# Cross attention over rows and columns: which queue moves x into the sums and stores the results

**Profiler page.** How to read it: one execution, slowest core, us unless ns; L and a number is a source line. 1 busy time by engine, 2 the same in 40 slices (tenths; PEclk the granted TensorE clock), 3 DMA queues, 4 the chain that set the end, 5 groups by cost and what they waited for, 6 DMA issues and landing times.

```text
span 3912.9 us, 68607 instructions
## 1 busy us (share of the span) xinstructions
PE 3854.7 (99%) x27588; PEld 3551.4 (91%) x27588; DVE 2088.1 (53%) x3220; ACT 1117.3 (29%) x1827; POOL 593.3 (15%) x492
## 2 busy tenths in 40 slices
PE   8999999999999999999999999999999999998899
PEld 7888999989999899998999999998999989997798
DVE  2247544674446744466444754457544674446644
ACT  2245211451114511154111631126211352114200
POOL 0025000340004300061000700016000340004100
PEclk9999999999999999999999999999999999999899
DMA  6546699867997589975999759996599866997399
GB/s 183 168 119 204 183 315 319 243 213 223 308 304 241 182 256 307 299 255 164 274 303 323 236 154 285 313 330 200 163 302 326 269 211 198 316 313 254 93 300 273
DMA packets 1002374, 970.70 MB, mean 248 GB/s; under 512 B 55760, under 2 KB 822352, under 8 KB 1002064
## 3 DMA queue, kind: packets, MB, share of 16 engines
q1 hardware_dynamic: 928672, 893.44, 76.8%
q10 hardware_dynamic: 73392, 72.88, 6.1%
HBM read 634.76 MB, written 331.35 MB: 247 GB/s over the span
## 4 chain that ended last, share of the span: by engine, by line
PE 96%; DMA 1%; ACT 1%; POOL 1%; DVE 0%; SPq 0%; issue 0%; POOLq 0%; DVEq 0%; ACTq 0%
PE ps L385 40%; PE ps L467 34%; PE ps L393 11%; PE ps L421 3%; PE ps L432 3%; PE ps L457 2%; PE ps L447 2%; PE ps L475 1%; DMA ring_a<-values 1%; POOL e_row L838 0%; POOL e_col L838 0%; DMA values<-v_out 0%; ACT ring_a L576 0%; ACT e_row L596 0%; ACT ring_a L581 0%
## 5 line engine op out<-in xcount | busy, mean ns | idle before, releaser
L385 PE MATMUL ps<-w_hi,x_hi 128*128 128x512 f32 x1712 | 689.4, 403 | 15.3 <-DVE x_lo L668 15.3
L678 DVE COPY v_out<-ps 128x512 f32<-128x512 f32 x288 | 198.5, 689 | 906.1 <-PE ps L385 704.7
L385 PE MATMUL ps<-w_hi,x_lo 128*128 128x512 f32 x1712 | 673.4, 393 | 0.0
L385 PE MATMUL ps<-w_lo,x_hi 128*128 128x512 f32 x1712 | 671.5, 392 | 0.0
L544 ACT ACTIVATE v_out<-ps 128x512 f32<-128x512 f32 x288 | 171.2, 595 | 1545.7 <-PE ps L385 927.8
L752 DVE SCALAR_TENSOR_TENSOR sums<-ps,gamma_bv,sums 128x384 f32<-128x384 f32 x768 | 460.7, 615 | 281.1 <-PE ps L467 281.1
L749 DVE TENSOR_TENSOR sums<-ps,sums 128x384 f32<-128x384 f32 x768 | 420.5, 556 | 279.5 <-PE ps L467 276.3
L467 PE MATMUL ps<-e_row,ring_a 96*128 96x96 f32 x4096 | 489.6, 279 | 4.1 <-DMA ring_a<-values 2.4
L467 PEld LDWEIGHTS ps<-e_row,ring_a 96*128 96x128 f32 x4096 | 480.5, 196 | 5.5 <-DMA ring_a<-values 3.3
L467 PE MATMUL ps<-e_col,ring_a 96*128 96x96 f32 x4096 | 475.9, 275 | 0.0
L467 PEld LDWEIGHTS ps<-e_col,ring_a 96*128 96x128 f32 x4096 | 468.4, 192 | 0.6
(11 more groups left out here) (71 smaller groups left out, 5547.6 us busy)
## 6 DMA issues: line engine op xcount, KB each, us to landing
ring_a<-values SPq DMA_DIRECT2D x1024, 192.0 KB, 6.3
values<-v_out SPq DMA_DIRECT2D x576, 256.0 KB, 4.0
sums<-x_dram SPq DMA_DIRECT2D x384, 384.0 KB, 7.5
out_dram<-sums SPq DMA_DIRECT2D x384, 384.0 KB, 5.7
ring_b<-values SPq DMA_DIRECT2D x512, 192.0 KB, 6.4
x_in<-x_dram ACTq DMA_DIRECT2D x139, 512.0 KB, 7.5
x_in<-x_dram SPq DMA_DIRECT2D x75, 512.0 KB, 4.6
ring_a<-x_dram SPq DMA_DIRECT2D x74, 512.0 KB, 4.8
```

The lines of the kernel that those rows point to most:

```text
L385: mm = nc.tensor.matmul(ps[:, V_BANK + t, 0:C], v[p][:, k, t * P:(t + 1) * P], w[:, k, :], start=(i == 0), stop=(i == V_STEPS - 1))
L678: nc.vector.tensor_copy(v_out[1][:, :], ps[:, V_BANK + 1, 0:C]).then_inc(v_kept[1], 1)
```

**Starting point.**

| what | us |
|---|---|
| median of three runs | 3919.61 |
| the profiled execution's own time | 3915.46 |
| its span in the trace | 3912.9 |
| TensorE busy | 3854.7 (99%) |
| VectorE busy | 2088.1 (53%) |
| ScalarE busy | 1117.3 (29%) |
| GpSimd busy | 593.3 (15%) |

**Computes.**

```python
q = jnp.einsum('oc,bchw->bohw', Wq, x) + bq[None, :, None, None]   # 64 channels
k = jnp.einsum('oc,bchw->bohw', Wk, x) + bk[None, :, None, None]   # 64 channels
v = jnp.einsum('oc,bchw->bohw', Wv, x) + bv[None, :, None, None]   # 512 channels
e_h = jnp.einsum('bchw,bcgw->bhwg', q, k)
e_h = jnp.where(eye[None], NEG_INF, e_h)
e_w = jnp.einsum('bchw,bchv->bhwv', q, k)
attn = jax.nn.softmax(jnp.concatenate([e_h, e_w], axis=-1), axis=-1)
a_h = attn[..., :H]
a_w = attn[..., H:]
out_h = jnp.einsum('bcgw,bhwg->bchw', v, a_h)
out_w = jnp.einsum('bchv,bhwv->bchw', v, a_w)
return gamma[0] * (out_h + out_w) + x
```

**Modification.** The loads of x into `sums` and the stores of the results that SyncE issued within the passes are issued by ScalarE now, at the same units of its own program. Ahead of them ScalarE does its work for the block that is due at that unit. SyncE keeps the y loads outside of the passes and the last store of each image. ScalarE waits for the units before a store to be kept (`att_kept`) and, ahead of a load, for the store that used the same rows (`out_stored`).

```diff
--- before.py
+++ after.py
@@ -226,6 +226,17 @@
                          x[b].rearrange("(t p) h w -> p t (h w)", p=P)[:, :, i * BP:(i + 1) * BP]
                          ).then_inc(x_loaded[slot(n)], 16)
 
+
+        def load_y(eng, b, ct, r):
+            eng.dma_start(sum_of(b, ct)[:, r * YR:(r + 1) * YR, :],
+                          x[b, ct * P:(ct + 1) * P, r * YR:(r + 1) * YR, :]
+                          ).then_inc(y_loaded[(b + ct) % 2], 16)
+
+        def store_y(eng, b, ct, r):
+            eng.wait_ge(att_kept, b * UNITS + ct * 2 * NU + NU + (r + 1) * (YR // R))
+            eng.dma_start(out[b, ct * P:(ct + 1) * P, r * YR:(r + 1) * YR, :],
+                          sum_of(b, ct)[:, r * YR:(r + 1) * YR, :]).then_inc(out_stored[r], 16)
+
         block_ = ctx.enter_context(nc.Block())
 
         @block_.sync
@@ -274,16 +285,6 @@
                 else:
                     src = v[:, u * R:(u + 1) * R, :]
                 sp.dma_start(ring(s), src).then_inc(v_in[s], 16)
-
-            def load_y(b, ct, r):
-                sp.dma_start(sum_of(b, ct)[:, r * YR:(r + 1) * YR, :],
-                             x[b, ct * P:(ct + 1) * P, r * YR:(r + 1) * YR, :]
-                             ).then_inc(y_loaded[(b + ct) % 2], 16)
-
-            def store_y(b, ct, r):
-                sp.wait_ge(att_kept, b * UNITS + ct * 2 * NU + NU + (r + 1) * (YR // R))
-                sp.dma_start(out[b, ct * P:(ct + 1) * P, r * YR:(r + 1) * YR, :],
-                             sum_of(b, ct)[:, r * YR:(r + 1) * YR, :]).then_inc(out_stored[r], 16)
 
             sp.dma_start(wv_raw, wv_t.rearrange("(t p) o -> p t o", p=P)).then_inc(params_in, 16)
             sp.dma_start(wkq_raw, wkq_t.rearrange("(t p) o -> p t o", p=P)).then_inc(params_in, 16)
@@ -300,7 +301,7 @@
                 if n == 3:
                     sp.wait_ge(lo_split, 2)
                 if 3 <= n < 3 + NY:
-                    load_y(0, 0, n - 3)
+                    load_y(sp, 0, 0, n - 3)
 
             for b in range(B):
                 more = b + 1 < B
@@ -319,7 +320,7 @@
 
                     for r in range(NY):
                         landed(b - 1, CT - 1, r)
-                        load_y(b, 0, r)
+                        load_y(sp, b, 0, r)
                 block(0)
                 for t in range(2):
                     sp.wait_ge(v_stored[t], (b + 1) * NB * 16)
@@ -331,7 +332,7 @@
                 for i in range(1, PASS_FIRST):
                     block(i)
                     for r in range(2 * i - 2, min(2 * i, NY)):
-                        load_y(b, 1, r)
+                        load_y(sp, b, 1, r)
                 if more:
 
                     sp.wait_ge(v_mm[1], next_n + PASS_FIRST)
@@ -344,20 +345,13 @@
                     if k + AHEAD < UNITS:
                         load_values(first + k + AHEAD)
                     r, rest = divmod(u, YR // R)
-                    if rest == 0 and rows and r:
-                        store_y(b, ct, r - 1)
-                    if rest == 0 and not rows and ct and r == 0:
-                        store_y(b, ct - 1, NY - 1)
-                    if rest == 1 and not rows and 0 < ct < CT - 1:
-                        landed(b, ct - 1, r)
-                        load_y(b, ct + 1, r)
                     if rest == 1 and not rows and more and ct == CT - 1 and 0 < r <= KQ_PIECES:
                         load_kq(b + 1, r - 1)
                     if more:
                         for i in blocks_before(k - 2):
                             store_values(next_n + i)
                             store_kq(next_n + i)
-                store_y(b, CT - 1, NY - 1)
+                store_y(sp, b, CT - 1, NY - 1)
             for r in range(NY):
                 landed(B - 1, CT - 1, r)
             for t in range(2):
@@ -642,8 +636,19 @@
                     keep_cols(b, c)
                     if c in NORM_AT:
                         beside(NORM_FIRST + NORM_AT.index(c))
-                for i in range(PASS_FIRST, NB):
-                    beside(i)
+                for k in range(UNITS):
+                    ct, u = divmod(k, 2 * NU)
+                    rows, u = divmod(u, NU)
+                    r, rest = divmod(u, YR // R)
+                    for i in blocks_before(k):
+                        beside(i)
+                    if rest == 0 and rows and r:
+                        store_y(act, b, ct, r - 1)
+                    if rest == 0 and not rows and ct and r == 0:
+                        store_y(act, b, ct - 1, NY - 1)
+                    if rest == 1 and not rows and 0 < ct < CT - 1:
+                        act.wait_ge(out_stored[r], (b * CT + ct) * 16)
+                        load_y(act, b, ct + 1, r)
 
         @block_.vector
         def _(dve):
```

**Outcome.** New time over old: 1.0232, so slower.

The changed kernel takes 4014.64 us in the median of four runs, against 3921.89 us for the kernel before beside it: a ratio of 1.0232, with a 95% interval of 1.0204 to 1.0259. That is 93 us slower, and outside the range that was given.

The account below looks back on a forecast made before the run. The prediction took TensorE to bound the kernel. From 3919.6 us it took off 3 us for the last image's waits for values and added nothing for a late x: 3917 us, range 3890 to 3965.

Parts of the forecast that it names:

- the term for a late x: Column passes of the middle channel groups: split some 4 us later, some 1 to 2 us remaining, TensorE doesn't wait.
- what could be gained: Little: TensorE idles 1.3 us or less per 100 us in ordinary passes, 1.4 + 6.4 us in the last image's.
- the 3 us that were taken off for the last image's waits for values: Last image: DMA-bound waits of 12.98 and 15.88 us cost some 14 us together; 3 us of gain expected.
- The wait for a kept unit: On SyncE: said to cost little now, since evictions follow the matmuls within about 0.62 us.
- The burst of y loads: Column passes, middle groups: ScalarE issues four or five 384 KB loads at once; x queues about 9 us behind them.
- The reserve: Next block starts 7.4 us after the split; less some 4 us delay and 1.05 + 1.22 us, 1 to 2 us remain.
- The strongest way to the other side: x load waits longer behind the burst; about 40 blocks start 1.5 us late, 3980 us; chance 0.30 of over 0.3% slower.

**Why the prediction was wrong.**

The prediction was no change within noise, 3917 us, and the kernel took 4014.64 us, 2.3% more. The main cause is the x load of the next image's blocks, which ScalarE issues: it comes late because ScalarE first waits for the last unit before a store, and lands later still because that 384 KB store goes into the same queue right ahead of it. ScalarE waited 135.5 us for x instead of 1.4 us. With the x load moved ahead of the y transfers, and everything else of the change kept, the kernel took 3935.71 us against 3923.3 us.

The step that failed is the term for a late x, which the prediction put at nothing: x_hi some 4 us later, 1 to 2 us left over, and so no wait of TensorE. The runs put it at about 80 of the 93 us, the part that came back with x issued first.

- **The size of what could be gained was right in kind.** TensorE bounds the passes, the bytes stay the same, and only some us were to be had. Moving only the y loads to ScalarE gave 3909.24 us, 14 us less than the kernel before. But the 3 us that were taken off for the last image's waits for values didn't come: from the last block to the end that kernel took 368.3 us against 368.5. Its profile is 7.1 us shorter, and 6.0 of these lie in the blocks of the passes, where the few late ones of the kernel before are gone.
- **The wait for a kept unit was judged at the wrong engine.** A unit is kept when VectorE has added its product to `sums`. The prediction said that SyncE's waits for this cost little. They do, on SyncE. On ScalarE they stand ahead of the x load. Before, x was issued 4.2 us ahead of its block in 127 of 139 blocks and never later than 3.3 us ahead; now, in 54 of the 62 blocks beside row units, from 0.5 us ahead to 0.4 us after its start. The prediction looked for trouble in the column passes alone and counted neither these waits nor the stores. By themselves the waits cost nothing, though: with ScalarE waiting for the units and SyncE issuing all transfers, the kernel took 3924.02 us. They used up the time in which x had lain ready, and the store ahead of x then overdrew it: with the stores and their waits alone on ScalarE it took 3988.47 us. Taking away either of the two, by issuing the stores six units later or x just ahead of the store, brought that down from a ratio of 1.0173 to 1.0068 and 1.0069.
- **The burst of y loads was the wrong suspect.** The prediction gave it about 9 us of queueing. Alone it costs nothing: x then took 7.5 us to land in the median, as before, since ScalarE issues the burst while VectorE still makes x_lo. It adds cost only once x is late: the loads raised the ratio from 1.0173 with the stores alone to 1.0232 with both. The place was not wrong: of 98.6 us that the blocks of the passes lost in the changed kernel, 72 fell beside column units, against 28 of 74 us with the stores alone.
- **The reserve was taken to the wrong deadline.** The prediction measured it up to the next block's start, 7.4 us after x_hi's usual start, and left 1 to 2 us over after a delay of 4 us. (Its own terms give less: x was issued 11.7 us ahead of x_hi, and 7.5 us to land with 9 us of queueing end 4.8 us too late, which leaves 0.3 us beside the 2.3 us for x_hi and x_lo.) But VectorE has x_lo in its order ahead of the evictions, so TensorE stops after a few more units, long before the next block. Over the passes in the profiles of all eight kernels, x_hi starts 7.57 us after its block's first matmul when all is well; with x_hi between 9.5 and 10 us (42 blocks) the block's period of 14.96 us grew by 0.98 us in the mean, and past 12 us (12 blocks) by 5.01 us. So x_hi can be about 2 us late for free. Past 9.5 us were 2 blocks before the change and 34 after it, and the blocks' periods add up to 98.6 us over the undisturbed ones after and 5.9 us before: the difference, 92.7 us, is most of the 103.7 us between the two profiles.
- **A late block was priced too low.** The strongest way to the other side had the right wait, x landing late, at 40 blocks of 1.5 us, though behind the burst and without the stores. There were 25 stalls, but the 93 us come to 3.7 us for each. In one of them TensorE stood for 2.64 us and then had a granted clock of 0.66 over 10 us, 3.4 us of full-speed work lost: 24 attention matmuls took 4.74 us instead of 2.67 us, and the first matmuls of the block were slower as well. Over the kernel, 65.7 us of slower work stand beside 38.0 us of added idling.

One late block also makes the next one late: there is a single x buffer in the passes, and its load can't be issued before the late x_lo is done. Ahead of the stall of 2.64 us, x_lo of the block before ended at 517.98 us; x was issued at 519.55 us, when the five y loads ahead of it in ScalarE's program were out, and its x_hi started only at 533.46 us.

What stays open is the smaller rest in the medians: 12 us with the x load first, and 23 and 19 us with the stores later and with x just ahead of the store. In the passes' blocks the run with the x load first lost 3 us more than the kernel before; some 11 us lie between the last block and the next image, in six images (24.33 us in the mean against 22.46). Why is not shown; in that run TensorE waited 9.2 us for one half of the values ring, against 1.9 us before. In the other two the blocks lost 10 us with the stores later and 20 us with x just ahead of the store, against 6 us before and 74 us with the stores alone: a late x load behind earlier stores is not quite free either.

**What to carry to other kernels.**

When an issue is moved to another engine's queue, ask two things of every transfer that this engine already issues: which new wait now stands ahead of it in the program, and which bytes now stand ahead of it in the queue. Each may be free alone and costly together; issue the transfer with the deadline first, as soon as its buffer is free. And measure its reserve to the first instruction that will stand still, here an eviction behind x_lo on VectorE, not to the instruction that uses the data.

**What the runs showed of the hardware.**

Two queues at once cost little by themselves: with the same transfers on the same two queues and only x ahead, the kernel was 0.25% slower than before (0.06% to 0.44%), and with only the y loads in the second queue it was 0.34% faster. The Trainium skill's page "DMA: Bandwidth & Descriptors", section "Issuing engines are not separate DMA queues", says that DMAs from several engines run on the same 16 DMA engines and that issuing from more than one saves only the time of issuing. The run with the loads alone agrees with it: it moved the same bytes at an unchanged 247 GB/s over the span. No run here shows how much of its 14 us is time of issuing.

The price of a short stall surprised me: behind 2.64 us without a matmul the granted clock read 0.66 over 10 us, which is 3.4 us of full-speed work, more than the stall itself. Over the kernel it was the same: the evictions' 37.6 us of stalls went with 65.7 us more busy time for the same matmuls.
